# Expert output products two steps behind their transposes in place of one, in a fused attention and mixture-of-experts kernel

## What was changed

Two of the lags behind the gate products grow together with the lag of the output products, each by one step: EO from 3 to 4, the gathers from 13 to 14, the sums and their stores from 15 to 16. The transposes stay at 2. The order inside a step and all buffers and waits are the same. The pipeline has one step more in all.

```diff
-    LOAD, PICK, HEAD, REST, DISPATCH, GATE, HIDDEN, OUTPUT, FETCH, COLLECT = -14, -11, -11, -10, -9, 0, 2, 3, 13, 15
+    LOAD, PICK, HEAD, REST, DISPATCH, GATE, HIDDEN, OUTPUT, FETCH, COLLECT = -14, -11, -11, -10, -9, 0, 2, 4, 14, 16
```

## The computation

```python
xb = layernorm(x)                                   # per sequence: 128 x 256
probs = softmax(xb @ w_router)                      # 16 experts
top_p, idx = top_k(probs, 2)
buf[e, slot] = xb[token]                            # dispatch, at most 16 slots for an expert
h = silu(buf[e] @ w_gate[e]) * (buf[e] @ w_fc[e])   # 256 -> 128
o = h @ w_proj[e]                                   # 128 -> 256
x = x + tanh(g_ffn) * sum_k(top_p[k] * o[idx[k], slot[k]])
```

## The kernel as it stood

| | before |
|---|---|
| median of 3 runs | 1745.43 us (1743.67 to 1748.07) |
| the profiled execution's own time | 1749.69 us |
| its span | 1747.9 us |
| PE busy | 1486.8 us (85%) |
| DVE busy | 1406.5 us (80%) |
| ACT busy | 1156.3 us (66%) |
| POOL busy | 977.6 us (56%) |
| bytes moved by DMA | 210.47 MB |

### One profiled run, no edit

How to read it: one execution, slowest core, us unless ns; L and a number is a source line. 1 busy time by engine, 2 the same in 40 slices (tenths; PEclk the granted TensorE clock), 3 DMA queues, 4 the chain that set the end, 5 groups by cost and what they waited for, 6 DMA issues and landing times. The chain is left out here.

```text
span 1747.9 us, 50860 instructions
## 1 busy us (share of the span) xinstructions
PE 1486.8 (85%) x16928; PEld 1205.1 (69%) x16928; DVE 1406.5 (80%) x3262; ACT 1156.3 (66%) x2289; POOL 977.6 (56%) x1478
## 2 busy tenths in 40 slices
PE   3899999999999899999999998996398888888880
PEld 3677776766766676666667666774398888788870
DVE  3788888888888888888888888887578787787763
ACT  3677877777777777677777777776365555555540
POOL 3565666556566566565565665663115555555556
PEclk9999999999999999999999999998599999999995
DMA  3135321221221211212212212110147888888876
GB/s 97 50 94 156 110 92 61 74 76 60 84 66 60 90 60 61 89 60 72 78 60 80 70 60 90 60 62 32 51 139 252 253 265 265 249 269 263 261 236 209
DMA packets 137543, 210.47 MB, mean 120 GB/s; under 512 B 16624, under 2 KB 69872, under 8 KB 137456
## 3 DMA queue, kind: packets, MB, share of 16 engines
q1 hardware_dynamic: 106736, 142.29, 26.0%
q0 software_dynamic: 12288, 33.57, 6.5%
q10 hardware_dynamic: 18432, 33.56, 5.3%
HBM read 125.47 MB, written 83.89 MB: 120 GB/s over the span
## 5 line engine op out<-in xcount | busy, mean ns | idle before, releaser
L596 DVE TRANSPOSE_TENSOR_REDUCE part_max<-ST 128x16 f32<-128x512 f32 x512 | 321.0, 684 | 64.7 <-PE ST L844 64.4
L425 ACT ACTIVATE probs_t<-ST 128x512 f32<-128x512 f32 x512 | 264.2, 603 | 28.7 <-PE ST L859 27.7
L871 PE MATMUL PO<-probs_t,v_aug 128*32 128x128 f32 x4096 | 194.0, 284 | 67.7 <-ACT probs_t L425 47.6
L1204 POOL DMA_INDIRECT first<-eo_d,code x128 | 132.9, 1038 | 197.4 <-DVE xr L1316 101.0
L871 PEld LDWEIGHTS PO<-probs_t,v_aug 128*32 128x32 f32 x4096 | 89.5, 109 | 160.1 <-ACT probs_t L425 142.8
L336 POOL TENSOR_TENSOR k_rot<-k_cos,k_sin 128x256 f32<-128x256 f32 x64 | 46.9, 732 | 260.8 <-DVE k_sin L634 260.8
L466 ACT ACTIVATE at_hi<-F 128x512 fp32r<-128x512 f32 x64 | 38.2, 597 | 205.3 <-PE F L891 205.3
L1327 PE MATMUL GU<-we_hi,s_hi 128*128 128x256 f32 x512 | 156.7, 306 | 0.0
L1328 PE MATMUL GU<-we_hi,s_lo 128*128 128x256 f32 x512 | 146.1, 285 | 0.0
L1329 PE MATMUL GU<-we_lo,s_hi 128*128 128x256 f32 x512 | 145.8, 285 | 0.0
L1204 POOL DMA_INDIRECT second<-eo_d,code x128 | 121.8, 952 | 41.6 <-issue 34.4
(11 more groups left out here) (155 smaller groups left out, 5574.6 us busy)
## 6 DMA issues: line engine op xcount, KB each, us to landing
eo_d<-eo ACTq DMA_DIRECT2D x128, 256.0 KB
x_in_sb<-x SPq DMA_DIRECT2D x64, 256.0 KB, 2.8
c_in_sb<-ctx_t SPq DMA_DIRECT2D x64, 256.0 KB, 2.9
xr_sb<-x SPq DMA_DIRECT2D x64, 256.0 KB, 4.1
x_d<-x SPq DMA_DIRECT2D x64, 256.0 KB, 4.2
xn_d<-xn SPq DMA_DIRECT2D x64, 256.0 KB, 4.3
raw<-xn_d SPq DMA_DIRECT2D x64, 256.0 KB
xr<-x_d SPq DMA_DIRECT2D x64, 256.0 KB
```

The lines of the kernel that those rows point to most:

```text
L425: act.activation(probs_t[:, b, i].rearrange("p j q -> p (j q)"), ST[i][:], ACT.Exp) \
L596: dve.tensor_reduce(part_max[:, i, 0], ST[i][:].rearrange("p (c l) -> p c l", l=32), AX_X, ALU.max, apply_transpose=True).then_inc(M["part ...
L871: last = pe.matmul(PO[32 * j:32 * j + 32, i * SEQ:(i + 1) * SEQ], v_aug[:, n.par, b, head], probs_t[:, b, i, j], start=True, stop=True)
L1204: pool.indirect_dma_start(out=dst[:, n.turn(3)], out_offset=None, in_=D["eo_d"][n.group].rearrange("r e c -> (r e) c"), in_offset=bass.Ind ...
```

## Expected

It took PE's 0.5 us wait before the output products to lengthen the expert part's 3.53 us steps. Half returned, 26 us less, plus about 2 us for the added step: 1745 - 26 + 2 = 1721 us, range 1700 to 1743.

## Timing with the edit

The kernel now needs 0.95% more time.

The kernel became slower: 1764.07 us (median of 10 runs, 1757.36 to 1769.60) against 1746.84 us (1743.67 to 1753.18), a ratio of 1.0095 with a 95% interval of 1.0078 to 1.0113. The prediction had said 1721 us, with 1700 to 1743 us as its range.

What follows compares the result with a forecast made beforehand.

Steps and rivals of the forecast that it cites:

- the wait goes: Expert part, before PE's output products: with two steps after the transposes, the 0.5 us a step wait for splits ends.
- ACT's delays are partly absorbed: Expert part: PE may run ahead, next limited by gate product and s_lo; half the wait, 0.22 us a step, returns.
- mostly for causes that are not PE's transposes: ACT before h_hi in the expert part: its 48.3 us idle was mostly put down to other causes.
- DMA as the next limit: Expert part transfers: DMA busy 0.83 at 265 GB/s; at 307 GB/s a step would take about 3.05 us.
- the rival that blamed a crowded DMA: Expert part: wait moves to gate product or gathers, extra step is paid, about 1750 us; slower by over 0.3%: chance 0.07.
- PE's own 2.83 us: PE's time for an expert step without waits, from the distance of two undisturbed output products; a disturbed step took 4.43 us.

## Review

### Why the prediction was wrong

**What it said.** PE idled 43.0 us in 85 steps before its output products; they waited for h_hi and h_lo of transposes made one step earlier; with two steps between them the wait would go, half of it (0.22 us a step, 26 us in all) would become time, and the result would be 1721 us. (Half of 43.0 us in 85 steps is 0.25 us, and there are 128 steps and not 120; that would make the gain 32 us and leaves the sign as it is.) It came to 1764.07 us against 1746.84 us, 1.0095 times (1.0078 to 1.0113).

**Right: the wait goes.** PE's idle time before the output products fell from 43.0 to 2.9 us between 1350 and 1650 us. PE does run ahead.

**The step that failed: "ACT's delays are partly absorbed".** The prediction took ACT's late starts as something that happens to PE from outside, at the same size whatever PE does, so that slack could only help. They are late signals of PE itself, and with the wait gone they grow. The main cause of the measured outcome is that the wait held PE back, and a PE that isn't held back makes its own signals later and stands still in the middle of its groups. With the wait alone put back into the changed kernel, all lags left as the change has them, it took 1754.15 us against 1752.04 us (1.0008, 0.9995 to 1.0022): about 15 of the 17 us come back. Between 1350 and 1650 us, standstills of PE inside a group of products, where the program has no wait, went from none to 45 (30.7 us) with the change and were one (0.6 us) with the wait back; the time for which ACT stood free with its input from PE made went from 79.6 to 120.1 us and back to 84.2 us. Of PE's signals on record, 2 of 247 came over 3 us after the end of their group in the kernel before, 51 of 183 with the change, and 1 of 252 with the wait back. PE had 43 us of waits before its output products and now has 30.7 us of standstills, 14.3 us before the dispatch products and some smaller waits. Altogether that is no less: with 2.83 us for an undisturbed step, 85 steps leave 59 us of the 300, and the 82 of the changed kernel leave 68. DVE waits 61.4 us in place of 35.3 before its product with the gate function.

A smaller part goes by PE's clock. Its mean granted clock between the first and the last gate product fell from 0.98 to 0.97, and the stretches at half clock add up to 7.2 us of lost PE time before and 12.3 us after. So at most 5 of the 14 us that were lost there are slower products; that the clock fell because of the standstills was not tested.

The sign was there in the profile before. ACT idled 48.3 us before h_hi, 27.7 us of it released by "remote" and 15.5 by "issue", and only 5.0 by PE's transposes; the prediction read that as "mostly for causes that are not PE's transposes". One such case in ACT's timeline of the kernel before:

```profile
1413.64 0.60 ACT L1246 ACTIVATE s_hi<-DS 128x512 fp32r<-128x512 f32 x1 [1.09 <-remote]
1415.15 0.39 ACT L1219 ACTIVATE h_hi<-HT 128x256 fp32r<-128x256 f32 x1 [0.92 <-remote]
```

And in PE's timeline of the same kernel:

```profile
1412.62 0.38 PE L1348 MATMUL HT<-ident_sb,gate 128*128 128x128 f32 x2
...
1416.10 0.36 PE L1327 MATMUL EO<-we_hi,h_hi 128*128 128x256 f32 x1 [1.21 <-ACT h_hi L1219]
```

The transposes ended at 1413.00 us, ACT was free at 1414.24 us, and h_hi began at 1415.15 us. The trace's record of semaphore updates has the signal of these transposes at 1415.13 us, 2.1 us late, among those of three other groups of PE, which ended at 1412.78 to 1414.89 us and were all signalled at 1415.09 to 1415.32 us. PE had run out of products at 1414.89 us. So PE's wait for h_hi was the last link of a chain that began with PE's own late signal, and the held signals came once PE stood at that wait. Such late starts came back about every third step: 27 of the 85 starts of h_hi stood for over 0.5 us with the input made.

**Wrong: DMA as the next limit.** The prediction held back half of the gain because of busy engines and put about 3.05 us a step on the transfers, at 307 GB/s. With the loads of x and normed x cut to a quarter (206 in place of 262 GB/s), the kernel before took 1750.52 us against 1751.13 us (0.9992): nothing. The changed order with the same small loads took 1777.41 us (1.0142), with 46 standstills inside PE's groups. So the rival that blamed a crowded DMA doesn't hold. Whether 3.05 us is a floor stays open, as no kernel came near it, but 307 GB/s isn't the most that DMA carries: 62 of the 300 one-microsecond stretches of the changed kernel had over 360. That rival, 1750 us, had the sign right and the cause wrong: the gathers and sums moved alone, with the step more, gave 1.0004 (0.9988 to 1.0019).

**Not what bounds the part: PE's own 2.83 us.** The prediction counted time given back to PE as time won. With four of 24 products of a step left out, the kernel before took 1766.49 us against 1752.31 us (1.0083), and the changed one 1754.78 us (1.0023). The test isn't clean, as PE's mean granted clock between 1350 and 1650 us fell with it, from 0.99 to 0.93 in the first of the two. But the products left out are 39 us of PE's work there (0.48 us in 81 steps) and the lower clock takes back some 19 us of the 300 at most, so that PE had less to do and the part still made 81 steps for 85. This points to the loop from PE over ACT and DVE back to PE, with its late signals, as what bounds the part; it is argued and not shown. In that pair the changed order is the faster one by 11.7 us, with 31 standstills inside PE's groups (15.9 us). The change isn't bad in itself, then; its loss was measured where PE has work for nearly its whole step.

**What stays open.** Why PE's signals come late. Shown is that it doesn't go away with a fifth less traffic, that with all products in place it is worse when PE isn't held back, and that it comes in a rhythm of steps (25 bundles of standstills in the 82 steps of the changed kernel, 27 late starts in the 85 of the kernel before). With fewer products, 23 of 235 signals came over 3 us late although the wait before the output products was in place, so holding PE back is not all that counts. The profile's queues of instructions were looked at as a cause. The rows of the changed kernel, 1350 to 1650 us, are packets, MB and share of the queues' time:

```profile
q14 instruction: 15, 0.12, 0.1%
q8 instruction: 1, 0.02, 0.0%
```

The packet of q8 holds 16 KiB and those of q14 hold 8 KiB each. Sixteen packets for 25 bundles don't match one for one, and their times don't fall together with the bundles. The Trainium skill says in "Runtime: NRT & Kernel Launch", section "Instruction fetch mechanics", that instructions are refilled in blocks of 16 KiB, 256 instructions; that would give a rhythm in PE's instructions, but these rows neither show such a refill in each bundle nor rule out one that the profile doesn't record. That the signals' path or PE's queue fills up was not tried. In the changed kernel ACT once stood from 1491.80 to 1495.93 us for gate products that had ended at 1490.96 us, and it stopped about 2 us before PE did, after a product begun at 1493.85 us, as if PE had a stock of instructions to work off. The Trainium skill, "Advanced Engine Details and Errata", section "Engine Queue Depths", gives TensorE a queue of 64; no run here measured its depth.

### What to carry to other kernels

A wait that shows as idle time on the busiest engine may be what paces it: before slack is added, follow the wait back to where its chain begins, and ask whether it starts with a late signal of the same engine. Releasers "remote" and "issue" beside an input that the timeline shows as finished are such a sign; here a further step of lag didn't absorb them. A cheap test is to keep the new order and put the old wait back in; here it separated the order from the pacing in one run.

### What the runs showed of the hardware that was not expected

- PE's signals that a group is done came up to 5 us after its last product (ended at 1490.96, signalled at 1495.91 us), several groups' signals within 0.4 us (1495.91 to 1496.27 us), while PE goes on with its products for some 2 us before it stops inside a group.
- The same program part did not get faster with 17% fewer products for PE (1.0083) nor with 21% less traffic (0.9992), although PE was busy 85% and DMA 83% of the time between 1350 and 1650 us. In the first case PE's granted clock had fallen too.
- The granted clock of PE, mean over 1350 to 1650 us, fell to 0.93 and 0.91 in the two kernels with fewer products, from 0.99 and 0.98, so that idle time given to PE was in part taken back by slower products (the mean product of h_hi with the high part of the weights took 328 ns for 309 in the kernel before with fewer products).
